# Packing of row maxima and residual update on Pool, first query copies on VectorE: a Flamingo-style block in fp32

**Profile.** The page is one execution under the profiler, slowest core; times in us unless marked ns, Lnnn a source line. Parts: engine busy times, 40 slices in busy tenths (PEclk is TensorE's granted clock), DMA queues, the critical chain, the costliest instruction groups (busy, mean ns, idle before and its releaser), DMA issues.

```text
span 357.8 us, 5645 instructions
## 1 busy us (share of the span) xinstructions
PE 308.2 (86%) x1874; PEld 211.5 (59%) x1874; DVE 247.8 (69%) x614; ACT 166.8 (47%) x327; POOL 97.0 (27%) x182
## 2 busy tenths in 40 slices
PE   3899999997998879999999999698356689999980
PEld 2546788886887646666666666455142356656540
DVE  4464597889969797788988988942976334444456
ACT  2532653464333055888798887645514012222102
POOL 2524201495360121121111210110147502333313
PEclk9999999999999996999999999969556579999996
DMA  6910000029440059953103100000012132231047
GB/s 178 351 30 3 0 0 3 1 125 386 102 103 8 2 178 410 378 65 90 30 3 91 31 0 2 2 0 1 0 49 105 64 91 77 83 95 50 25 144 238
DMA packets 18921, 32.13 MB, mean 90 GB/s; under 512 B 3886, under 2 KB 14969, under 8 KB 18255
## 3 DMA queue, kind: packets, MB, share of 16 engines
q1 hardware_dynamic: 17278, 27.85, 24.8%
q0 software_dynamic: 1536, 3.68, 2.9%
q10 hardware_dynamic: 80, 0.26, 0.2%
HBM read 18.54 MB, written 9.70 MB: 79 GB/s over the span
## 4 chain that ended last, share of the span: by engine, by line
PE 67%; DVE 18%; DMA 5%; issue 4%; ACT 3%; SPq 1%; POOL 1%; POOLq 0%; DVEq 0%; ACTq 0%
PE psum L1212 12%; PE psum L1326 8%; PE psum L1311 8%; PE psum L1433 7%; PE psum L1228 5%; PE psum L1297 5%; PE psum L1450 3%; PE psum L1271 3%; DVE mx L821 3%; PE psum L1143 3%; PE psum L1449 2%; PE psum L1154 2%; PE psum L1415 2%; PE psum L1166 2%; DMA yg<-ypair 2%
## 5 line engine op out<-in xcount | busy, mean ns | idle before, releaser
L821 DVE TENSOR_REDUCE mx<-psum 128x4 f32<-128x1024 f32 x64 | 77.6, 1221 | 14.5 <-PE psum L1297 14.2
L566 ACT ACTIVATE ex<-psum 128x512 f32<-128x512 f32 x128 | 73.1, 601 | 26.4 <-PE psum L1311 25.1
L1311 PE MATMUL psum<-qT,kband 64*128 64x256 f32 x256 | 54.1, 328 | 1.7 <-ACT ex L566 1.3
L1311 PEld LDWEIGHTS psum<-qT,kband 64*128 64x128 f32 x256 | 35.6, 194 | 18.7 <-issue 10.1
L1297 PE MATMUL psum<-kband,qT 64*128 64x512 f32 x128 | 43.4, 461 | 3.3 <-DVE mx L821 2.5
L1326 PE MATMUL psum<-ex,vpack 128*32 128x256 f32 x512 | 36.0, 401 | 0.7 <-ACT ex L566 0.7
L1212 PE MATMUL psum<-xnT,wg 128*128 128x256 f32 x128 | 31.3, 388 | 2.1 <-DVE h L758 2.1
L1228 PE MATMUL psum<-wd,hs 128*128 128x256 f32 x128 | 29.9, 383 | 1.8 <-DVE x L792 1.8
L1212 PE MATMUL psum<-xnT,wu 128*128 128x256 f32 x128 | 30.2, 379 | 0.0
L1022 DVE TENSOR_TENSOR hx<-sgx,psum 128x176 f32<-128x176 f32 x24 | 8.1, 335 | 29.3 <-ACT sgx L622 29.3
L1212 PEld LDWEIGHTS psum<-xnT,wg 128*128 128x128 f32 x128 | 24.5, 195 | 6.2 <-DVE h L758 2.3
(11 more groups left out here) (171 smaller groups left out, 552.8 us busy)
## 6 DMA issues: line engine op xcount, KB each, us to landing
wx<-in_wx SPq DMA_DIRECT2D x1, 8160.0 KB, 26.4
kband<-kT SPq DMA_DIRECT2D x64, 64.0 KB, 2.0
xbuf<-zeros SPq DMA_DIRECT2D x1, 2176.0 KB, 6.6
etok<-xbuf SPq DMA_DIRECT2D x16, 136.0 KB, 2.1
ypair<-zeros SPq DMA_DIRECT2D x1, 2048.0 KB, 11.3
yg<-ypair SPq DMA_DIRECT2D x8, 256.0 KB, 4.9
x<-in_x SPq DMA_DIRECT2D x4, 256.0 KB, 4.4
wg<-in_wg SPq DMA_DIRECT2D x1, 1024.0 KB, 4.9
```

The lines of the kernel that those rows point to most:

```text
L566: nc.scalar.activation(ex[:, k % 2, 2 * u + v, :, :], bank[SCORE_BANKS[u]].rearrange("p (c t) -> p c t", c=CB), ACT.Exp, scale=float(HD) * ...
L821: V.tensor_reduce(mx[:, c, hd:hd + G], psum[:, b0:b0 + 2, :].rearrange("p u (v t) -> p (u v) t", v=2), AX.X, ALU.max).then_inc(s["max_done ...
L1311: mm = M.matmul(bank[SCORE_BANKS[u]][:, S * c:S * c + S], kband[rows, b % 2, kv, v, c * P:c * P + P], qT2[rows, kv, :], start=True, stop=True)
```

**Old kernel.**

| what | us |
|---|---|
| median of 3 runs (lowest, highest) | 358.64 (357.86, 360.05) |
| the profiled execution, time and span | 359.63, 357.8 |
| busy: TensorE / VectorE / ScalarE / Pool | 308.2 / 247.8 / 166.8 / 97.0 |
| of 25 us of attention, 175 to 200 us, busy: TensorE / VectorE / ScalarE / Pool | 24.34 / 21.98 / 20.91 / 4.03 |
| row maxima on VectorE, 64 of 1,024 columns, one takes | 1.221 |
| exponentials on ScalarE, 128 of 512 columns, one takes | 0.601 |

**Task.**

```python
def _L1_xattn_ref(q, k, v):
    B, S, E = q.shape
    H, KV = (NUM_Q_HEADS, NUM_KV_HEADS)      # 32, 8
    D = E // H                               # 8
    G = H // KV                              # 4
    scale = math.sqrt(D)
    qh = q.reshape(B, S, KV, G, D).transpose(0, 2, 3, 1, 4)
    kh = k.reshape(B, S, KV, D).transpose(0, 2, 1, 3)
    vh = v.reshape(B, S, KV, D).transpose(0, 2, 1, 3)
    scores = jnp.einsum('bkgsd,bktd->bkgst', qh, kh) / scale
    weights = jax.nn.softmax(scores, axis=-1)
    out = jnp.einsum('bkgst,bktd->bkgsd', weights, vh)
    return out.transpose(0, 3, 1, 2, 4).reshape(B, S, E)

x = x + jnp.tanh(g_xattn[0]) * _L0_xattn_ref(_layernorm(x), ctx_512, ...)
x = x + jnp.tanh(g_ffn[0]) * _L0_ffn_ref(_layernorm(x), ...)
x = x + jnp.tanh(g_xattn[1]) * _L1_xattn_ref(_layernorm(x), ctx_512, ctx_512)
x = x + jnp.tanh(g_ffn[1]) * _L1_ffn_ref(_layernorm(x), ...)
```

**Modification.** Pool takes over the packing of the maxima from VectorE for all 16 pairs of steps, and the residual update of batches 0 to 2: it multiplies the reciprocals by the gate in place, scales the outputs with them and adds them to x. VectorE keeps the row maxima, the reciprocals, and the residual of batch 3. The copies of the first turn of the queries, pairs 2 to 15, go from ScalarE to VectorE, where in even steps they stand behind the first row maximum and ahead of the copy of the turn back; pairs 0 and 1 stay on ScalarE. On Pool the packing of maxima and of queries alternate, and a few constants that the last layer needs are made between them.

```diff
@@ -396,21 +396,54 @@
                 pool.tensor_tensor(qpk[:, :, heads, 16:24], src, qpk[:, :, heads, 0:8].bitcast(F32),
                                    ALU.subtract).then_inc(s["q_ready"], 1)
 
+            def set_max(i):
+                heads = slice(8 * (i % 4), 8 * (i % 4) + 8)
+                pool.wait_ge(s["max_done"], 4 * i + 4)
+                pool.tensor_copy(qpk[:, :, heads, 24], mx[:, :, heads]).then_inc(s["m_hi"], 1)
+                pool.wait_ge(s["m_hi"], i + 1)
+                pool.tensor_tensor(qpk[:, :, heads, 25], mx[:, :, heads], qpk[:, :, heads, 24].bitcast(F32),
+                                   ALU.subtract).then_inc(s["m_ready"], 1)
+
+            def gated_reciprocals(b):
+                pool.wait_ge(s["o_rec"], b + 1)
+                pool.tensor_tensor(orec[:], orec[:], tg[:, 1:2].to_broadcast([P, CB * G * NKV]),
+                                   ALU.mult).then_inc(s["o_gated"], 1)
+
+            def residual(b, i):
+                orv = orec[:].rearrange("p (c g k o) -> p c k g o", c=CB, g=G, o=1)
+                xc = x[:, CB * b + i, :]
+                pool.wait_ge(s["o_gated"], b + 1)
+                if CB * b + i > 0:
+                    pool.wait_ge(s["x3_ready"], CB * b + i)
+                pool.tensor_tensor(osc[:], outs[:, i, :, :, 0:HD].rearrange("p g k d -> p k g d"),
+                                   orv[:, i, :, :, :].to_broadcast([P, NKV, G, HD]), ALU.mult).then_inc(s["o_scaled"], 1)
+                pool.wait_ge(s["o_scaled"], CB * b + i + 1)
+                pool.tensor_tensor(xc, xc, osc[:].rearrange("p k g d -> p (k g d)"), ALU.add).then_inc(s["x3_ready"], 1)
+
+            for i in range(4):
+                pack_queries(i)
+            scale_and_shift(2, "ln2")
             for i in range(PAIRS):
-                pack_queries(i)
-                if i in (3, 4):
-                    scale_and_shift(i - 1, "ln2")
-
-            pool.iota(iota[:], [[1, NE]], base=0, channel_multiplier=0,
-                      allow_small_or_imprecise_dtypes=True).then_inc(s["iota_ready"], 1)
-            pool.iota(rowid[:], [[P, NC]], base=1, channel_multiplier=1,
-                      allow_small_or_imprecise_dtypes=True).then_inc(s["iota_ready"], 1)
-            pool.memset(ones[:], 1.0).then_inc(s["ones_set"], 1)
-            pool.memset(upper[:], 1.0).then_inc(s["upper_set"], 1)
-            pool.wait_ge(s["upper_set"], 1)
-
-            pool.affine_select(out=upper[:], in_=upper[:], compare_op=ALU.is_gt, fill=0.0, base=0,
-                               pattern=[[1, P]], channel_multiplier=-1).then_inc(s["upper_ready"], 1)
+                set_max(i)
+                if i == 0:
+                    scale_and_shift(B - 1, "ln2")
+                if i + 4 < PAIRS:
+                    pack_queries(i + 4)
+                if i >= 6 and i % 4 == 2:
+                    gated_reciprocals(i // 4 - 1)
+                    for c in range(CB):
+                        residual(i // 4 - 1, c)
+                if i + 5 == PAIRS:
+                    pool.iota(iota[:], [[1, NE]], base=0, channel_multiplier=0,
+                              allow_small_or_imprecise_dtypes=True).then_inc(s["iota_ready"], 1)
+                    pool.iota(rowid[:], [[P, NC]], base=1, channel_multiplier=1,
+                              allow_small_or_imprecise_dtypes=True).then_inc(s["iota_ready"], 1)
+                    pool.memset(ones[:], 1.0).then_inc(s["ones_set"], 1)
+                    pool.memset(upper[:], 1.0).then_inc(s["upper_set"], 1)
+                    pool.wait_ge(s["upper_set"], 1)
+
+                    pool.affine_select(out=upper[:], in_=upper[:], compare_op=ALU.is_gt, fill=0.0, base=0,
+                                       pattern=[[1, P]], channel_multiplier=-1).then_inc(s["upper_ready"], 1)
             for b in range(B):
                 rsqrt(b, "ln3", mv, veps, rstd, 1e-5)
             pool.wait_ge(s["ln3_norm"], NC - CB)
@@ -546,11 +579,8 @@
                         exps1(3)
 
             def q1_copy(i):
-                j = i % 4
                 act.wait_ge(s["q1_tr"], i + 1)
-                if i >= 4:
-                    act.wait_ge(s["t1_mm"], 4 * (i - 3))
-                nc.scalar.copy(qT1[:, 2 * j:2 * j + 2, :],
+                nc.scalar.copy(qT1[:, 2 * i:2 * i + 2, :],
                                bank[TURN_BANK].rearrange("p (k t) -> p k t", k=2)).then_inc(s["q1_copied"], 1)
 
             def q2_copy(i):
@@ -594,8 +624,6 @@
                 weight_exp(k, 0, 0)
                 if n == 1:
                     q1_copy(1)
-                if n % 2 == 0 and 2 <= n // 2 + 1 < PAIRS:
-                    q1_copy(n // 2 + 1)
                 if n % 2 == 1 and 0 <= (n - 3) // 2 < PAIRS:
                     q2_copy((n - 3) // 2)
                 weight_exp(k, 0, 1)
@@ -817,18 +845,20 @@
             def row_max(n, c):
                 hd = G * (n % NKV)
                 b0 = MAX_BANKS[c][0]
+                if n % 2 == 0 and n >= NKV and c == 0:
+                    dve.wait_ge(s["m_ready"], n // 2 - 3)
                 dve.wait_ge(s["t1_mm"], 2 * n + c + 1)
                 V.tensor_reduce(mx[:, c, hd:hd + G],
                                 psum[:, b0:b0 + 2, :].rearrange("p u (v t) -> p (u v) t", v=2),
                                 AX.X, ALU.max).then_inc(s["max_done"], 1)
 
-            def set_max(i):
-                heads = slice(8 * (i % 4), 8 * (i % 4) + 8)
-                dve.wait_ge(s["max_done"], 4 * i + 4)
-                V.tensor_copy(qpk[:, :, heads, 24], mx[:, :, heads]).then_inc(s["m_hi"], 1)
-                dve.wait_ge(s["m_hi"], i + 1)
-                V.tensor_tensor(qpk[:, :, heads, 25], mx[:, :, heads], qpk[:, :, heads, 24].bitcast(F32),
-                                ALU.subtract).then_inc(s["m_ready"], 1)
+            def q1_copy(i):
+                j = i % 4
+                dve.wait_ge(s["q1_tr"], i + 1)
+                if i >= 4:
+                    dve.wait_ge(s["t1_mm"], 4 * (i - 3))
+                V.tensor_copy(qT1[:, 2 * j:2 * j + 2, :],
+                              bank[TURN_BANK].rearrange("p (k t) -> p k t", k=2)).then_inc(s["q1_copied"], 1)
 
             def bt_copy(gi):
                 k0, k1 = GROUPS[gi % NG]
@@ -843,13 +873,14 @@
 
                 def reciprocals():
                     dve.wait_ge(s["bt_copied"], NG * (b + 1))
+                    if b >= 1:
+                        dve.wait_ge(s["o_scaled"], CB * b)
                     V.reciprocal(orec[:], outs[:].rearrange("p c g k d -> p (c g k) d")[:, :, HD]).then_inc(s["o_rec"], 1)
 
                 def scaled(i):
                     dve.wait_ge(s["o_rec"], b + 1)
                     orv = orec[:].rearrange("p (c g k o) -> p c k g o", c=CB, g=G, o=1)
-                    if i > 0:
-                        dve.wait_ge(s["x3_ready"], CB * b + i)
+                    dve.wait_ge(s["x3_ready"], CB * b + i)
                     V.tensor_tensor(osc[:], outs[:, i, :, :, 0:HD].rearrange("p g k d -> p k g d"),
                                     orv[:, i, :, :, :].to_broadcast([P, NKV, G, HD]), ALU.mult).then_inc(s["o_scaled"], 1)
 
@@ -865,19 +896,20 @@
 
                 if n < STEPS:
                     row_max(n, 0)
+                if n % 2 == 0 and 2 <= n // 2 + 1 < PAIRS:
+                    q1_copy(n // 2 + 1)
                 if n in TURN_BACK_AT:
                     bt_copy(TURN_BACK_AT[n])
                 b, late = divmod(n - LAG - 2 - NKV, NKV)
-                steps = x3_steps(b) if 0 <= b < B and late < 3 else None
+                steps = x3_steps(b) if 0 <= b < B and late < (3 if b == B - 1 else 1) else None
                 if steps and late > 0:
                     steps[2 * late]()
                 if n < STEPS:
                     row_max(n, 1)
-                    if n % 2 == 1:
-                        set_max(n // 2)
                 if steps and late == 0:
                     steps[0]()
-                    steps[1]()
+                    if b == B - 1:
+                        steps[1]()
                 elif steps and late == 1:
                     steps[3]()
 
```

More of the change, by code:

```diff
@@ L188, in build @@
             "q1_tr q1_copied t1_mm max_done m_hi m_ready q2_tr q2_copied "
-            "s2_mm exp_done pv_mm pv_copied bt_tr bt_copied o_rec o_scaled x3_ready "
+            "s2_mm exp_done pv_mm pv_copied bt_tr bt_copied o_rec o_gated o_scaled x3_ready "
             "dram_zero ld_gate ld_wx iota_ready ones_set upper_set upper_ready ln3_stats "
```

**Estimate beforehand.** The prediction took TensorE to bound the attention stage. Its terms, 358.6 + 6.8 (turn back) + 0.7 (second turn) - 1.0 (batch ends), gave 365.1 us; it took 364.6 us for possible overlap with existing stalls, range 359.5 to 369.0.

**Effect.** Slower: a run takes 2.1% more time than it did.

| | before | after |
|---|---|---|
| median, four runs of each side by side | 359.21 us | 366.10 us |
| ratio of the times | | 1.0211 (95% interval 1.0174 to 1.0248) |
| profiled execution: time, span | 359.63, 357.8 us | 365.43, 362.9 us |
| busy: TensorE / VectorE / ScalarE / Pool | 308.2 / 247.8 / 166.8 / 97.0 us | 306.1 / 247.2 / 160.7 / 113.2 us |

The kernel became slower, as forecast (364.6 us). Ratios are taken over the executions within 1.5% of the fastest of their kernel, while medians are over all of them, so the two need not fit.

A forecast was written before the change was run, and what follows sets the result against it.

The forecast's parts named there:

- TensorE bounds the stage: Attention: TensorE's pieces follow without a gap, 3.10 us per ordinary step; VectorE holds it up only at a batch's end.
- The wait at the turn back: Turning outputs back waits for VectorE's first-query copy behind the row maximum: about 0.85 us in eight steps, 6.8 us.
- The second turn: Second query turn in the other even steps comes about when the copy ends: 0.1 to 0.2 us each, below 1 us.
- freed batch ends: Batch ends in attention: taking maxima and residual off VectorE gives back about 0.35 us per batch, about 1 us over three.
- Pool takes maxima and residual without harm: Pool, idle for most of the attention stage, should carry maxima and residual within the two steps it has.
- ScalarE's relief: Attention, ScalarE: 0.58 us less per copy, in fourteen copies, gives nothing by itself.
- The rival: Attention: row maxima and exponentials set the pace, lighter ScalarE and freed batch ends win, about 354.5 us; faster by over 1%: 0.12.

**Why the prediction was right, and which of its terms were off.**

The main cause of the slowdown is the place of the copy, and it was forecast. TensorE turns first queries, second queries and outputs through one PSUM bank, and each turn waits until the one before it has been copied out. The change put the copies of the first query turn on VectorE behind a row maximum of 1.22 us. In the eight steps that also turn outputs back, TensorE had ended its attention-value products about 0.8 us before that copy ended (190.14 against 190.96 us in one of them) and stood still for about 0.95 us each time: 7.6 us in the changed kernel's trace, 0 us before. With the copies still on VectorE but ahead of the row maximum, the time was 0.996 of the kernel before (0.991 to 1.001) instead of 1.021 and 1.029, and this wait was gone. That run isolates the cause: same engine, same number of copies, same length, another order.

The traces show the same when the attention is cut in two, at the first scores of step 8 (first column: from the stage's first scores to there; second: from there to its last scores; third: the granted clock from 117 to 150 us):

| kernel | first eight steps, us | the other 24, us | clock |
|---|---|---|---|
| before | 26.9 | 77.5 | 0.90 |
| changed, first and second trace | 28.1, 27.5 | 85.9, 85.9 | 0.84, 0.90 |
| changed, copies ahead of the row maximum | 26.9 | 76.7 | 0.90 |
| changed, copies back on ScalarE | 27.5 | 76.9 | 0.84 |
| changed, copies on ScalarE in steps with a turn back only, first and second trace | 28.3, 29.7 | 76.7, 76.8 | 0.84, 0.79 |
| before, copies on VectorE behind the row maximum | 28.5 | 91.8 | 0.84 |

Behind step 8 only the kernels that make the turn back wait are slower than the one before.

The Trainium skill (PSUM — Partial Sum Buffer, "Engine vs sequencer instructions") states that the queues of ScalarE, VectorE and GpSimd are strict FIFO. The trace agrees: the queries to be copied had been in the bank since 188.36 us, and VectorE copied them at 190.28, after the row maximum it held first, though it stood idle for 0.18 us ahead of that one, waiting for its scores.

Step by step:

- **TensorE bounds the stage, so any stop of it is lost.** Right. Before, TensorE's chain of eight steps took 26.33 us without a gap in ordinary steps; in the changed kernel it took 28.86 us, 2.53 us more, with three turns back of about 0.96 us in it and 0.39 us given back. In these 28.86 us nothing of the stops was made up.
- **The wait at the turn back, 0.85 us in eight steps, 6.8 us.** Right in place and number, 0.1 us short in size: about 0.95 us each, 7.6 us. The copy took 0.68 us (estimated 0.67). The estimate used 0.36 us for 216 columns, but that is the mean of copies of 216 and of 144 columns; those of 216 took 0.38 us, which would have made it 0.69. The forecast had the row maximum start 1.10 us before the products' end; with the scores waited for it started 1.00 us before, at 189.14 for an end at 190.14.
- **The second turn, below 1 us.** Undersized. It waited 3.0 us in six turns. One of them, at the stage's start, took 1.8 us: there the pipeline is not yet filled, step 2 has neither second scores nor value products, and TensorE came to its second turn at 124.94 us while VectorE still had a row maximum ahead of the copy, which ended at 126.57 us. The forecast read one filled step and spread it over all. The other five come to 1.2 us. Not all of the 1.8 us was lost: the kernel before waited 0.48 and 0.63 us for row maxima at the same place, in front of the scores of step 3, and the changed kernel no longer did. The scores of step 4 came only 0.6 us later in the stage than before. With waits for row maxima 1.4 us shorter in all, the second turn cost 1.6 us net, where the sum had 0.7.
- **About 1 us back from freed batch ends.** Right per batch: eight steps take 25.94 us with the copy first, 0.39 us less than before (estimated 0.35); the 1.2 us of waits for the outputs' copy that went away belong here. Within the attention only two of the three ends count, 0.8 us behind step 8 with the copy first and 0.6 us with the copies on ScalarE. It is too small to be measured in the time: with the copies back on ScalarE and the rest on Pool the kernel took 0.9985 of the time before, interval 0.9953 to 1.0017.
- **Pool takes maxima and residual without harm.** Right. It takes longer for them than VectorE (0.68 and 0.73 us for scaling and adding 256 columns against 0.42 and 0.48 us, the gate's product included), but with the copies on ScalarE nothing of the loss was left.
- **ScalarE's relief gives nothing.** Right: its busy time fell by 6.1 us and its idle time in front of the exponentials rose from 26.4 to 37.4 us. The cleaner comparison has no wait at the turn back on either side: behind step 8 the attention took 76.7 us with the copies on VectorE, ahead of the row maximum, and 76.9 us with them on ScalarE.
- **The rival, that row maxima and exponentials set the pace** and the lighter queues give 4 us: the traces refute it. In the kernel before, VectorE idled 14.2 us for scores and ScalarE 25.1 us.

The sum of 365.1 us had no term for the clock, which it needed. In the changed kernel a stretch at half clock of some 4 us, which the kernel before did not have there, cost about 1.3 us: the pair of steps with it took 202.47 - 193.63 = 8.84 us, others with one turn back 7.5 us. The lower clock in the first eight steps (0.84 against 0.90) made another 0.6 us in that execution and none in the second trace of the same kernel. That the number came so near is in part luck: the attention took 9.5 and 9.0 us longer in the two traces, the forecast's terms add up to 6.5 us, and the first comparison gave 6.9 us, the second 11.4. The forecast of 364.6 us is 1.5 us below the first measurement of 366.1 us; the second one, 369.64 us against 358.23 us, would put the change at 3%, and its time beyond the range's upper end of 369.0 us.

What stays open: the kernel with six copies on VectorE, in steps without a turn back, was timed 1.0% slower in one comparison and 0.9% faster in another. Its two traces agree behind step 8, at 76.7 and 76.8 us, below the 77.5 us of the kernel before, so in the steady steps these copies cost nothing. Its executions spread from 354.05 to 363.45 us, those of the kernel with the copies first from 353.94 to 364.32 us, those of the kernel before only from 356.83 to 360.55 us; part of this is the clock in the first eight steps, and what makes the rest no run shows.

**What to carry to other kernels.**

When a buffer is handed round between uses, look up what stands ahead of each copy in the queue of the engine that makes it, and compare its end with the time at which the next user is ready; busy shares do not show it, and moving work to the engine with more idle time can cost more than the work. A copy that releases a buffer belongs ahead of the long instruction, not behind it: here that order alone was worth 2 to 3%. And read the filling of a pipeline apart from its steady steps: one wait there was longer, at 1.8 us, than the other five of its kind together, but only about 0.6 us of it was lost, since it took the place of waits that were there before.

**What the runs showed of the hardware.**

- **Between 150 and 225 us the clock fell only in the kernels that made TensorE wait.** There the granted clock was 1.00 in the kernel before and in every kernel without the wait at the turn back (copies on ScalarE, copy first, copies on ScalarE at turns back, twice). It was 0.98 in the changed kernel, both times, and 0.93 with the copies alone on VectorE. In the changed kernel (columns: stretch and its length, busy us of TensorE and its instructions, the same for weight loads, VectorE, ScalarE and Pool, granted clock, DMA share, GB/s):

```profile
188.00:192.00 4.00, 3.04 (x34) 2.01 (x33) 3.16 (x4) 2.06 (x6) 0.45 (x2) 1.00 0.29 67
192.00:194.00 2.00, 2.00 (x19) 1.31 (x20) 1.79 (x2) 1.90 (x4) 1.00 (x4) 0.87 0.44 100
194.00:196.00 2.00, 2.00 (x19) 0.96 (x13) 0.63 (x1) 0.74 (x2) 0.00 (x0) 0.50 0.48 107
196.00:198.00 2.00, 2.00 (x20) 1.55 (x20) 1.24 (x2) 1.40 (x3) 0.03 (x1) 0.78 0.30 65
```

The stretch with the wait, TensorE busy 3.04 of 4 us, is followed by one at 0.50 of full speed, the 1.2 GHz level, in which the products of one step took 1.86 us instead of 1.00. Most waits of this length were not followed by such a stretch, so no count is drawn from it. The Trainium skill (TensorE: Matmul & The Clock Gate, "Part 1: The HAM clock gate") states that the clock follows how busy the engine has been recently; that between 150 and 225 us only the kernels with waits lost clock agrees with it. Before 150 us every kernel had a stretch at 0.50, between 128 and 147 us, and how long it lasted differed between executions: from 117 to 150 us the granted clock was 0.90 in three traces, 0.84 in four and 0.79 in one, and the two traces of the changed kernel had 0.84 and 0.90.

- **The way to the attention differed by up to 4.8 us between executions of the same instructions.** Its first scores came at 117.3, 117.7, 120.6, 120.7, 120.9, 121.3, 121.7 and 122.1 us in eight traces. Most of the gap between the first two traces opens in the first 30 us: the four transposes of a chunk still took 1.05 us at 29.06 us in the kernel before, and 0.59 us from 24.48 us on in the changed kernel. The view gives a granted clock of 1.00 in both from 20 to 30 us, but the records of the clock begin only at 31.3 us in the trace before and at 22.8 us in the changed kernel's; for the time ahead of them the 1.00 stands for no record. In the eight traces they begin at 22.5 and 22.8 us where the attention began at 117.3 and 117.7 us, and between 28.5 and 31.3 us where it began at 120.6 us or later. The products' times point to the lower clock level until then; no record shows it. Comparing two spans of one execution each would have put the change at 5.1 us; the stage by itself shows 9.5 us.
